# Three weight buffers, an interleaved epilogue and a reordered loop in the last stage of a fused transformer kernel

### Which function is being tuned?

```python
def _L1_ffn_ref(x, qweights, scales, biases, lora_a, lora_b, ln_gamma, ln_beta):
    def _dequant(q, scale):
        w = q.astype(jnp.float32) / 7.5 - 1.0
        return w * jnp.repeat(scale, GROUP, axis=1)
    def _qlora_linear(x, q, scale, bias, la, lb):
        w = _dequant(q, scale)
        base = jnp.einsum('btd,od->bto', x, w) + bias
        lora = jnp.einsum('btr,or->bto', jnp.einsum('btd,rd->btr', x, la), lb)
        return base + lora
    ...
    h = x
    for blk in range(3):
        i0, i1 = (2 * blk, 2 * blk + 1)
        y = _qlora_linear(h, qweights[i0], scales[i0], biases[i0], lora_a[i0], lora_b[i0])
        y = _layernorm(y, ln_gamma[blk], ln_beta[blk])
        y = jax.nn.gelu(y, approximate=False)
        y = _qlora_linear(y, qweights[i1], scales[i1], biases[i1], lora_a[i1], lora_b[i1])
        h = y + h
    return h

x = x + _layernorm(_L1_ffn_ref(_layernorm(x, axis=-1), ...), axis=-1)
```

### What does the change do?

wbuf3 is a third weight buffer, in memory that the attention stage used (xnT, qT); matrix i goes to buffer i mod 3. `prep_matrix` is split into `prep_big`, which can prepare some of the eight chunks, and `prep_lora` with staging tiles of its own. The dequantizing multiply goes from VectorE to GpSimd. The next block's first matrix is prepared in the iterations qt 0, 1 and 2, its second in qt 5, 6 and 7. y1 runs three tiles ahead; the statistics of the next tile and the low-rank product of y1(qt+3) are issued before y2(qt), and y1(qt+3) after it. Every second multiply of the apply phase goes from GpSimd to VectorE. In the third block the epilogue of a tile is issued inside the loop, after that tile's h.

```diff
+        self.wbuf3 = A("wbuf3", [128, 8, 1024], BF16, alias="xnT")
+        self.lora_laF = A("lora_laF", [128, 8, 32], F32, alias="v_sb", sub=54272)
+        self.lora_lbF = A("lora_lbF", [32, 1024], F32, alias="v_sb", sub=55296)
...
+    W3 = (M.wbuf1, M.wbuf2, M.wbuf3)
...
+    def prep_big(i, gate, js):
+        wb = W3[i % 3]
+        vv = 0
+        for j in js:
...
+            tsv = p.add("vector", lambda e, slot=slot: e.tensor_scalar(
+                M.scrF2[:], M.wstage_i[:, slot, :], 1.0 / 7.5, -1.0, ALU.mult,
+                ALU.add), waits=tw, inc=["ve", f"wf{slot}"])
+            p.ws_free[slot] = p.c(f"wf{slot}")
+            vv = p.add("gpsimd", lambda e, j=j, wb=wb: e.tensor_mul(
+                wb[:, j, :], M.scrF2[:], M.screp[:]),
+                waits=[("ve", tsv), ("dsc", dsv)], inc="ge")
+            p.screp_gate = ("ge", vv)
+            p.scrF2_gate = ("ge", vv)
+        return ("ge", vv)
...
+    w_big[0] = prep_big(0, None, list(range(NF)))
+    w_lora[0] = prep_lora(0, None)
+    w_big[1] = prep_big(1, None, list(range(NF)))
+    w_lora[1] = prep_lora(1, None)
...
     for s in range(3):
-        i0, i1 = 2 * s, 2 * s + 1
+        a, b = 2 * s, 2 * s + 1
         if s > 0:
-            w_ready = [w_next0, prep_matrix(i1, 1, w_lastuse[1])]
+            w_lora[b] = prep_lora(b, prev_y2_last)
...
+        y1q[2] = y_group(a, M.hT, h_qt_ready[2], slice(1024, 1536), 2, l1v=l1v3)
+        qmv = emit_stats(0)
         for qt in range(NQ):
...
-            if qt + 2 < NQ:
-                y1q[qt + 2] = y_group(0, i0, M.hT, h_qt_ready[qt + 2],
-                                      slice((qt + 2) * 512, (qt + 3) * 512),
-                                      (qt + 2) % 3, l1v=l1v_next)
             h0 = M.apply_scr[:, 0:512]
...
+                eng1 = "gpsimd" if aslot == 0 else "vector"
...
-                g1 = p.add("gpsimd", lambda e, oc=oc, asl=asl, slot=slot:
+                g1 = p.add(eng1, lambda e, oc=oc, asl=asl, slot=slot:
                            e.tensor_mul(asl, M.ySB[:, slot, oc, :], M.a_bc[:]),
-                           waits=pw, inc="ge")
+                           waits=pw, inc=("ge" if aslot == 0 else "ve"))
...
+            if qt + 3 < NQ:
+                l1v_next = y_lora(a, M.hT, h_qt_ready[qt + 3],
+                                  slice((qt + 3) * 512, (qt + 4) * 512),
+                                  extra=[("mm", y1q[qt + 2][1])])
+            if qt + 1 < NQ:
+                qmv = emit_stats(qt + 1)
+            y2_evs, y2_last = y_group(b, M.feat8, g_ready, slice(0, 512), slot)
...
-            if qt == NQ - 2 and s < 2:
-                y1_all = max(v for (_, v) in y1q.values())
-                lora_lastuse[0] = ("mm", y1_all)
-                w_next0 = prep_matrix(2 * s + 2, 0, ("mm", y1_all))
+            if s == 2:
+                emit_epilogue_qtile(p, M, io, qt,
+                                    M.hT[:, :, qt * 512:(qt + 1) * 512],
+                                    h_qt_ready[qt], "const",
+                                    io.get("last", False))
+            if qt + 3 < NQ:
+                y1q[qt + 3] = y_group(a, M.hT, h_qt_ready[qt + 3],
+                                      slice((qt + 3) * 512, (qt + 4) * 512),
+                                      (qt + 3) % 3, l1v=l1v_next)
+            if s < 2:
+                nx0, nx1 = 2 * s + 2, 2 * s + 3
+                g0 = None if s == 0 else prev_y2_last
+                if qt == 0:
+                    prep_big(nx0, g0, [0, 1, 2])
+                elif qt == 1:
+                    prep_big(nx0, None, [3, 4, 5])
+                elif qt == 2:
+                    w_big[nx0] = prep_big(nx0, None, [6, 7])
+                elif qt == 5:
+                    y1_all = max(v for (_, v) in y1q.values())
+                    lora_lastuse[0] = ("mm", y1_all)
+                    prep_big(nx1, ("mm", y1_all), [0, 1, 2])
+                    w_lora[nx0] = prep_lora(nx0, ("mm", y1_all))
+                elif qt == 6:
+                    prep_big(nx1, None, [3, 4, 5])
+                elif qt == 7:
+                    w_big[nx1] = prep_big(nx1, None, [6, 7])
...
-    for qt in range(NQ):
-        emit_epilogue_qtile(p, M, io, qt,
-                            M.hT[:, :, qt * 512:(qt + 1) * 512],
-                            h_qt_ready[qt], "const", io.get("last", False))
```

More of the change, by code:

```diff
@@ L1044, in emit_f1 @@
     p.screp_gate = None
-    w_ready = [prep_matrix(0, 0, None), prep_matrix(1, 1, None)]
-    w_lastuse = [None, None]
-    lora_lastuse = [None, None]
-    p.ysb_gate = [None, None, None]
[L1051 to L1056, removed]
+    p.lora_scr_gate = None
+    p.scrF2_gate = None
@@ new lines, in emit_f1 @@
+    W3 = (M.wbuf1, M.wbuf2, M.wbuf3)
+    w_big = {}
+    w_lora = {}
+    lora_lastuse = [None, None]
+    def prep_big(i, gate, js):
+        wb = W3[i % 3]
+        vv = 0
+        for j in js:
+            slot = j % 2
+            w = [(f"wf{slot}", p.ws_free[slot])]
+            if gate and j == js[0]:
+                w.append(gate)
+            dv = p.add("sync", lambda e, i=i, j=j, slot=slot: e.dma_start(
+                out=M.wstage_i[:, slot, :], in_=qwT[i, j * 128:(j + 1) * 128, :]),
+                waits=w, inc=f"dw{slot}", dma=True)
+            sg = [p.screp_gate] if p.screp_gate else []
+            dsv = 0
+            for g in range(8):
+                dsv = p.add("sync", lambda e, i=i, j=j, g=g: e.dma_start(
+                    out=M.screp[16 * g:16 * (g + 1), :],
+                    in_=scT[i, 8 * j + g:8 * j + g + 1, :].broadcast_to([16, D])),
+                    waits=(sg if g == 0 else ()), inc="dsc", dma=True)
+            tw = [(f"dw{slot}", dv)]
+            if gate and j == js[0]:
+                tw.append(gate)
+            if p.scrF2_gate:
+                tw.append(p.scrF2_gate)
+            tsv = p.add("vector", lambda e, slot=slot: e.tensor_scalar(
[8 more added lines that the diff above has]
+        return ("ge", vv)
@@ new lines, in prep_lora @@
+    def prep_lora(i, gate):
+        li = i % 2
+        lw = [gate] if gate else []
+        if p.lora_scr_gate:
+            lw.append(p.lora_scr_gate)
+        dv = p.add("sync", lambda e, i=i: e.dma_start(
+            out=M.lora_laF[:], in_=laT[i].rearrange("(a p) r -> p a r", p=128)),
+            waits=lw, inc="dla", dma=True)
+        lv = p.add("vector", lambda e, li=li: e.tensor_copy(
+            M.la_bf[:, li, :, :], M.lora_laF[:]), waits=[("dla", dv)], inc="ve")
+        dv2 = p.add("sync", lambda e, i=i: e.dma_start(
+            out=M.lora_lbF[:], in_=lbT[i]),
+            waits=([gate] if gate else []), inc="dlb", dma=True)
+        lv2 = p.add("vector", lambda e, li=li: e.tensor_copy(
+            M.lb_bf[:, li, :], M.lora_lbF[:]), waits=[("dlb", dv2)], inc="ve")
+        p.lora_scr_gate = ("ve", lv2)
+        return ("ve", lv2)
@@ L1057, in y_lora @@
+    w_big[0] = prep_big(0, None, list(range(NF)))
+    w_lora[0] = prep_lora(0, None)
+    w_big[1] = prep_big(1, None, list(range(NF)))
+    w_lora[1] = prep_lora(1, None)
+    p.ysb_gate = [None, None, None]
+    def y_lora(mi, src3, src_ready, qsl, extra=()):
+        li = mi % 2
+        lw = [src_ready, w_big[mi], w_lora[mi]] + list(extra)
+        if p.pO_gate[li]:
+            lw.append(p.pO_gate[li])
+        if lora_lastuse[li]:
+            lw.append(lora_lastuse[li])
         for j in range(NF):
-            mv = p.add("tensor", lambda e, j=j, qsl=qsl, wslot=wslot: e.matmul(
-                M.pf[2 + wslot][0:32, :], M.la_bf[:, wslot, j, :], src3[:, j, qsl],
+            mv = p.add("tensor", lambda e, j=j, qsl=qsl, li=li: e.matmul(
+                M.pf[2 + li][0:32, :], M.la_bf[:, li, j, :], src3[:, j, qsl],
@@ L1062, in y_lora, with y_group @@
                 inc=("mm" if j == NF - 1 else None))
[L1063 to L1066, removed]
-        return l1v
-    def y_group(wslot, imat, src3, src_ready, qsl, slot, l1v=None):
+        l1v = p.add("vector", lambda e, li=li: e.tensor_copy(
+            M.l1_bf[:, li, :], M.pf[2 + li][0:32, :]), waits=[("mm", mv)],
+            inc="ve")
+        p.pO_gate[li] = ("ve", l1v)
+        return l1v
+    def y_group(mi, src3, src_ready, qsl, slot, l1v=None):
+        li = mi % 2
+        wb = W3[mi % 3]
         if l1v is None:
-            l1v = y_lora(wslot, src3, src_ready, qsl)
+            l1v = y_lora(mi, src3, src_ready, qsl)
         evs = []
@@ L1074, in y_group @@
             pfk = M.pf[oc % 2]
-            w0 = [src_ready, w_ready[wslot], ("ve", l1v)]
+            w0 = [src_ready, w_big[mi], w_lora[mi], ("ve", l1v)]
             if p.pf_gate[oc % 2]:
@@ L1078, in y_group @@
             for j in range(NF):
-                p.add("tensor", lambda e, oc=oc, j=j, pfk=pfk, qsl=qsl, wslot=wslot:
-                      e.matmul(pfk[:],
-                               (M.wbuf1, M.wbuf2)[wslot][:, j, oc * 128:(oc + 1) * 128],
+                p.add("tensor", lambda e, oc=oc, j=j, pfk=pfk, qsl=qsl, wb=wb:
```

(88 more changed lines are left out.)

### Where does the old version spend its time?

The page is one execution under the profiler, slowest core; times in us unless marked ns, Lnnn a source line. Parts: engine busy times, 40 slices in busy tenths (PEclk is TensorE's granted clock), DMA queues, the critical chain, the costliest instruction groups (busy, mean ns, idle before and its releaser), DMA issues.

```text
span 8303.2 us, 57221 instructions; the slowest of 8 cores (8280.2 to 8303.2 us)
## 1 busy us (share of the span) xinstructions
PE 4812.0 (58%) x18624; PEld 1732.4 (21%) x18624; DVE 2825.7 (34%) x4841; ACT 3006.2 (36%) x4569; POOL 609.3 (7%) x708
## 2 busy tenths in 40 slices
PE   3545667787793332555666778878146636626641
PEld 1221222222221111222122222222112212202210
DVE  4434333212215665443433222221622222232236
ACT  1212444565472121221344445656213313323331
POOL 0000100000000000000110000000001101111110
PEclk8776888898896665777788889989568868868875
DMA  2111111001101123111111110010320020020003
GB/s 74 33 52 53 46 41 40 27 22 37 36 8 66 69 84 114 36 33 60 46 44 40 39 37 22 26 36 11 113 70 0 8 76 0 8 70 9 0 16 144
DMA packets 120316, 362.17 MB, mean 44 GB/s; under 512 B 24464, under 2 KB 24464, under 8 KB 120016
## 3 DMA queue, kind: packets, MB, share of 16 engines
q1 hardware_dynamic: 120016, 358.51, 13.2%
HBM read 291.07 MB, written 67.37 MB: 43 GB/s over the span
## 4 chain that ended last, share of the span: by engine, by line
PE 50%; DVE 19%; DMA 13%; ACT 7%; POOL 5%; issue 3%; SPq 2%; DVEq 0%; POOLq 0%; ACTq 0%
PE pf L1080 9%; PE pf L782 8%; PE pf L822 8%; PE pf L811 7%; POOL apply_scr L1178 4%; DMA xq<-xbuf 4%; PE pf L626 3%; PE pf L875 3%; ACT probs L792 3%; PE pf L716 3%; PE pf L645 3%; PE pb L472 2%; DMA xbuf<-xq 2%; POOL probs L800 2%; DVE xq L562 2%
## 5 line engine op out<-in xcount | busy, mean ns | idle before, releaser
L792 ACT ACTIVATE probs<-pf,negM_col 128x512 bf16<-128x512 f32 x2304 | 1586.3, 688 | 810.5 <-PE pf L782 796.9
L811 PE MATMUL pf<-probs,v_sb 128*128 128x512 bf16 x2304 | 909.8, 395 | 443.3 <-ACT probs L792 249.6
L472 PE MATMUL pb<-ident_bf,prep_bf 128*128 128x128 bf16 x1536 | 198.5, 311 | 1246.9 <-DVE prep_bf L328 459.2
L833 DVE RECIPROCAL rcp_row<-pf 1x512 f32<-1x512 f32 x128 | 428.3, 3346 | 1437.3 <-PE pf L822 1433.4
L782 PE MATMUL pf<-qT,kT 128*128 128x512 bf16 x2304 | 899.2, 400 | 0.0
L822 PE MATMUL pf<-probs,ones_col 128*1 128x512 bf16 x2304 | 888.5, 386 | 0.0
L800 POOL TENSOR_SCALAR_AFFINE_SELECT probs<-probs 128x512 bf16<-128x512 bf16 x512 | 313.3, 612 | 5463.2 <-ACT probs L792 5463.2
L1093 ACT ACTIVATE ySB<-pf,bcol 128x512 bf16<-128x512 f32 x384 | 264.0, 688 | 981.3 <-PE pf L1085 981.3
L1080 PE MATMUL pf<-hT,wbuf 128*128 128x512 bf16 x1536 | 369.5, 384 | 172.9 <-DVE l_bf L1064 172.9
L531 ACT ACTIVATE sq<-pb 128x1024 bf16<-128x1024 bf16 x128 | 131.1, 1024 | 923.2 <-DVE cols L525 923.2
L1058 PE MATMUL pf<-feat,la_bf 128*32 128x512 bf16 x192 | 85.3, 624 | 621.8 <-ACT feat L1182 621.8
(11 more groups left out here) (127 smaller groups left out, 5317.5 us busy)
## 6 DMA issues: line engine op xcount, KB each, us to landing
xq<-xbuf SPq DMA_DIRECT2D x128, 512.0 KB, 3.2
xbuf<-xq SPq DMA_DIRECT2D x96, 512.0 KB, 2.6
xq<-x SPq DMA_DIRECT2D x64, 512.0 KB, 3.5
rcp_bc<-rowrt SPq DMA_DIRECT2D x128, 256.0 KB, 3.1
xq4f<-xbuf SPq DMA_DIRECT2D x64, 512.0 KB, 4.2
wstage<-wqkvT SPq DMA_DIRECT2D x48, 512.0 KB, 4.4
wstage_i<-qwT SPq DMA_DIRECT2D x48, 512.0 KB, 3.8
screp<-scT SPq DMA_DIRECT2D x384, 64.0 KB, 2.3
```

Of the source, the lines that this page charges most:

```text
L472: v = p.add("tensor", lambda e, j=j: e.transpose(M.pb[pslot][:, j, :], M.prep_bf[:, prep_slot, j * 128:(j + 1) * 128], M.ident_bf[:]), wai ...
L792: ev = p.add("scalar", lambda e, kc=kc, h=h, ps=ps: e.activation(M.probs[:, kc % 2, :], ps[:], AF.Exp, bias=M.negM_col[:, h:h + 1], scale= ...
L811: p.add("tensor", lambda e, h=h, kc=kc, pO=pO: e.matmul(pO[:], M.v_sb[:, kc, h * 128:(h + 1) * 128], M.probs[:, kc % 2, :], start=(kc == 0 ...
L833: rc = p.add("vector", lambda e, pR=pR: e.reciprocal(M.rcp_row[:], pR[0:1, :]), waits=rw, inc="ve")
```

### How fast was the old version?

| what | value |
|---|---|
| time, median of 3 runs | 8387.92 us (8343.89 to 8393.35) |
| the profiled execution's own time | 8304.74 us |
| its span, slowest core | 8303.2 us |
| busy over the span: TensorE / ScalarE / VectorE / GpSimd | 58% / 36% / 34% / 7% |
| TensorE busy, 6180 to 6750 us (first block) | 309.95 of 570 us, granted clock 0.78 |
| TensorE busy, 6750 to 6850 us (block boundary) | 43.13 of 100 us, granted clock 0.72 |
| TensorE busy, 8060 to 8303 us (epilogue) | 35.65 of 243 us, granted clock 0.52 |

### What was expected?

The last stage was taken as bound by serial weight preparation between blocks, a loop of alternating engines and a serial epilogue, no engine full. 120 + 25 + 60 - 25 = 180 us saved, 8388 to 8208 us, range 8090 to 8310.

### Did it help?

Run time went down by 1.7%.

The changed kernel takes 8248.71 us (median of 10 runs, 8164.7 to 8327.77) where the kernel before, in the same comparison, takes 8390.25 us. The ratio is 0.9826 with a 95% interval of 0.9758 to 0.9893: about 146 us faster, between 90 and 203, where 180 us had been predicted. The measured time lies inside the predicted range of 8090 to 8310 us, 41 us above the predicted 8208 us.

What follows compares the result with a forecast made beforehand.

Steps and rivals of the forecast that it cites:

- loop term: Loop of the last stage: fewer GpSimd multiplies and one low-rank product hidden under the apply phase save 2.5 us over 24 iterations, 60 us.
- the weight preparation taken off the two block boundaries: Between blocks of the last stage: 100 us exposed per boundary, at two boundaries; a third buffer saves 120 us in all.
- The first matrix hid under y1: At each block boundary: with a third buffer the first matrix, 43 us exposed before, is prepared under y1 matmuls.
- the 40 us for it: At each boundary 40 us stay: the second matrix, in iterations 5 to 7, has no y1 to hide it; VectorE waits in order.
- The epilogue inside the loop: Third block's epilogue, 243 us after the loop before: issued inside the loop, it gains 25 us.
- two of y1's eight groups: Epilogue in the loop: its ScalarE and VectorE work precedes the next y1 evictions, so only two y1 groups run under it.
- The slower multiply ahead of the first block: Sixteen chunks before the first block: the multiply moved to GpSimd stays exposed, up to 3 us each, adding about 25 us.
- the statistics stay serial: In the loop: statistics still wait behind the GELUs on ScalarE, the square root behind y1 evictions, so phases stay serial.
- strongest case for the other side: Last stage: epilogue stops VectorE, ScalarE and y1, TensorE's clock drops, GpSimd multiplies delay apply phases; ends near 8420 us.

### Why was the prediction right, and where its loop term was wrong?

The main cause of the gain is the weight preparation taken off the two block boundaries. The prediction had 100 us exposed at each, of which 60 us would go; the traces give 60.8 us at the first boundary and 56.6 us at the second. With the preparation put back, one matrix whole near the block's end and the other whole behind the block, and everything else of the change kept, the kernel took 1.002 times the time of the kernel before (0.9981 to 1.0058): nothing of the gain was left, and the stretch over the boundary went from 195.6 to 277.0 us. The first matrix hid under y1 as forecast: the iterations with its chunks took 70.4, 72.1 and 70.7 us, the two without them 69.5 and 70.3 us.

The reason that not all of it went was also read rightly, though the 40 us for it were estimated without a working, so that their size came out is in part luck: the second matrix is prepared where no y1 is left to cover it, and VectorE takes its instructions in order. The iterations with its chunks took 74.8 and 66.9 us where those without took 54.9 us, and the chain from a block's last reciprocal to the next block's first matmul ends in a GpSimd multiply and the wait for a low-rank factor's DMA.

The epilogue inside the loop was forecast at 25 us of gain; the third block with its epilogue got 31.5 us shorter, and with the epilogue alone put back the stage was 34 us longer by the shortest core. It moves 211 us of work, as the time after the last reciprocal (284.3 us with the epilogue behind the loop, 73.7 us inside) tells, and loses most of that again in iterations of 93 to 94 us instead of 70 us: the epilogue's serial chain runs over VectorE and ScalarE, and ScalarE takes y1's evictions only behind it. As the prediction had it, two of y1's eight groups ran under the epilogue; in the third block's first tile TensorE then waited 5.95 us for ScalarE.

The slower multiply ahead of the first block was forecast at 25 us lost, from an estimate of up to 3 us; it measured 2.34 us and 13.9 us were lost.

The step that failed is the loop term: 2.5 us per tile, 60 us over 24 tiles, from a low-rank product hidden under the apply phase and from fewer GpSimd multiplies. From the first y1 of the first block to its sixth reciprocal it took 427.8 us before and 427.2 us after. Two things stand behind that: the five iterations gained only 1.3 us each, 71.9 us on average before and 70.6 us after, and the start of the block, up to the first reciprocal, lost 6.0 us, 68.1 us before and 74.1 us after.

The iterations first. The forecast parts did come. One inner tile of either kernel, from its timeline:

| part of one tile | before, us | after, us |
|---|---|---|
| reciprocal to last GELU | 19.1 | 18.5 |
| low-rank product of y1 on TensorE's path | 1.8 | 0 |
| statistics | 8.2 | 10.6 |
| low-rank product of y2 with its copy | 4.4 | 4.4 |
| y2, y1, last eviction and square root | 37.2 | 37.2 |
| whole tile, reciprocal to reciprocal | 70.8 | 70.7 |

In these two tiles 2.4 us were gained and the statistics took 2.4 us back. The tile before is of the shorter of two kinds: in every other one there y2 began at the low clock, its first group of eight matmuls took 3.6 us instead of 1.9 us and the tile some 72.5 us, and this became rarer in the kernel after (one tile of these five); most of the 1.3 us is that. The prediction said that the statistics stay serial, and counted them at an unchanged price. They moved from behind y2, a dense stretch, to behind the apply phase, in which TensorE had been idle. Busy time by stretch of the kernel before (stretch, length, busy us and count of five engines, granted clock, DMA share, GB/s): y2, statistics, y1.

```profile
6356.60:6373.80 17.20, 17.20 (x73) 6.33 (x74) 2.98 (x7) 4.81 (x7) 0.00 (x0) 1.00 0.00 1
6375.60:6383.80 8.20, 4.66 (x17) 1.00 (x17) 0.68 (x1) 4.40 (x7) 0.00 (x0) 1.00 0.00 0
6383.80:6401.20 17.40, 17.29 (x73) 6.31 (x71) 3.19 (x5) 4.89 (x8) 0.00 (x0) 1.00 0.00 1
```

and of the kernel after: apply phase, statistics, low-rank product of y2, y2 with y1.

```profile
6466.00:6485.00 19.00, 0.37 (x2) 0.07 (x1) 12.76 (x15) 8.25 (x11) 7.25 (x5) 0.58 0.18 58
6485.30:6495.90 10.60, 7.70 (x15) 1.04 (x15) 0.00 (x0) 5.07 (x9) 0.00 (x0) 0.50 0.01 2
6495.90:6500.30 4.40, 3.64 (x9) 1.03 (x8) 0.68 (x1) 0.00 (x0) 0.00 (x0) 0.55 0.00 0
6500.30:6534.80 34.50, 34.47 (x144) 12.66 (x144) 7.98 (x15) 10.31 (x15) 4.69 (x2) 1.00 0.06 16
```

The statistics ran at a granted clock of 1.00 before and of 0.50 after, in these tiles and in all others with a y1 in flight (the second to sixth of each block) of the two traces. These are the two levels, 2.4 and 1.2 GHz, that the Trainium skill names in "TensorE: Matmul & The Clock Gate", section "What's actually happening", with the lower one the default and the higher one reached by activity; the trace agrees in that the 0.50 follows the idle apply phase.

That the matmuls' speed matters although squares on ScalarE pace the round is seen in the round itself: square, matmul on the square, next square, through one buffer. The matmul stands in that cycle. Groups, of the kernel before:

```profile
L1133 PE MATMUL pf<-sqscr,ones 128*128 128x512 bf16 x192 | 74.5, 388 | 91.6 <-ACT sqscr L1127 91.6
```

and after:

```profile
L1186 PE MATMUL pf<-sqscr,ones 128*128 128x512 bf16 x192 | 114.6, 597 | 469.0 <-ACT sqscr L1180 469.0
```

A round took 1.11 us before and 1.33 us after: seven rounds, 1.5 us of the 2.4 us. The other 0.9 us is order: the first square now waits for the last GELU with nothing of TensorE's to cover it, where before it ran under y1's low-rank product.

Then the start of a block. Before, the first tile's statistics stood ahead of the third y1; after, behind it. Busy time by stretch, of the kernel before: statistics, then the third y1 up to the first reciprocal:

```profile
6160.50:6168.70 8.20, 4.66 (x17) 1.00 (x17) 0.68 (x1) 4.40 (x7) 0.00 (x0) 1.00 0.00 0
6168.70:6187.40 18.70, 17.28 (x73) 6.31 (x71) 3.19 (x5) 6.10 (x9) 0.00 (x0) 1.00 0.00 1
```

and of the kernel after: statistics behind the third y1, then what is left up to the first reciprocal:

```profile
6309.30:6320.20 10.90, 7.51 (x17) 1.08 (x16) 0.00 (x0) 5.72 (x9) 0.00 (x0) 0.63 0.00 0
6320.20:6324.40 4.20, 3.29 (x10) 1.02 (x9) 3.22 (x6) 0.63 (x1) 0.00 (x0) 0.74 0.00 0
```

The statistics took 2.7 us more, and VectorE's work on their sums, which ran under y1 before, stands alone: 4.2 us, where before 1.4 us were left behind y1. That is 5.5 of the 6.0 us; the second and third block lost 6.1 and 5.2 us in the same place. The prediction did not count this.

That it is the clock that slows the rounds, and what it costs, the runs with added matmuls show. With TensorE kept at work through the apply phase and within the statistics, the clock stayed at 1.00, rounds took 1.11 us and y2's low-rank product 1.9 us instead of 3.6 us, an iteration 67.6 us where the kernel after had 69.5 to 70.7 us in most, and the stage got 55 to 64 us shorter. That this is close to the 60 us that the loop had been expected to give is chance: up to 1.7 us of it per tile, so up to 41 us in all, is not what the change lost, for the low-rank product of y2 ran at the low clock before as well. With the work added in the apply phase alone the clock fell again in the statistics, to 0.59, and only 10 to 13 us were gained. With the statistics moved back behind y2 the clock fell there too in most tiles, to some 0.62, and the iteration was 71.7 us. Where it stayed at 1.00, with rounds of 1.11 us, the iteration still took 71.1 to 71.6 us, because then y2 began at the low clock, 19.0 us instead of 17.2 us. The low clock behind the idle apply phase thus moved to other work with the order; of these runs only those with added matmuls filled that phase. The 26 to 38 us that the moved statistics gained came from chunks prepared beside the statistics at the boundary.

The prediction's strongest case for the other side, an epilogue that stops everything and ends near 8420 us, was half right in the mechanism, since a tile with an epilogue took 23 us longer, and wrong in the sum.

Open stays why the same sparse statistics kept the clock at 1.00 in every tile of the kernel before that has a y1 in flight, and behind y2 in the changed order only in some. One difference is a low-rank product of eight matmuls between y2 and the statistics in the kernel before, under which the first square ran; without it TensorE waited 1.1 us for that square, in tiles that kept the clock as in tiles that lost it. Putting it back was not tried.

### What carries over to other kernels?

When one-off work stands between blocks, a further buffer pays by the exposed time that it covers: read that from the gap between the last use of the old data and the first of the new, and look for how much work is left to cover it, since here 74.8 and 66.9 us iterations remained where no y1 was in flight. When moving a sparse TensorE section, price it at the low clock too and not by its old rows alone: here it ran at 0.50 behind an idle stretch, and behind a dense one it kept 1.00 in some tiles and fell to some 0.62 in others. Ask also what will then stand behind the idle stretch, for here that ran at the low clock instead. And an epilogue in a loop is worth only what does not share the loop's in-order engines: of 211 us moved, 31 to 34 us were won.

### What was not expected of the hardware?

Dense work does not hand its clock on to a sparse section: 17 us of back-to-back matmuls at 1.00 were followed, after 2.4 us without a matmul, by statistics at 0.59, and y2, at 1.00 when it ended, after 1.1 us without one by statistics at some 0.62 in most tiles and at 1.00 in the others; with the idle phase filled and two more matmuls in each 1.11 us round it stayed at 1.00. Extra work that computes nothing made the stage 55 us shorter.

GpSimd's multiply of 128x512 took 1.16 us as the first of a tile, with VectorE idle, and 1.6 us beside VectorE's adds. The "GPSIMD Engine Reference" of the Trainium skill, section 1 "Specifications", has the two engines share their SBUF interfaces, with contention when VectorE runs instructions with two SBUF inputs; the 0.45 us agree with that, though no run here isolates it.
